# State-space layer: the second half of the input projection moved ahead of the sum over states of chunk 5 on TensorE

### What is the reference?

```python
xr = x @ in_proj_w.T + in_proj_b
x_in, res = jnp.split(xr, 2, axis=-1)
xc = silu(causal_conv(x_in, conv_w) + conv_b)
delta, Bp, Cp = jnp.split(xc @ x_proj_w.T + x_proj_b, [64, 80], axis=-1)
delta = softplus(delta @ dt_proj_w.T + dt_proj_b)
dA = jnp.exp(delta[..., None] * A)                       # 16 states
dBu = delta[..., None] * Bp[:, :, None, :] * xc[..., None]
_, ys = jax.lax.associative_scan(op, (dA, dBu), axis=1)  # h = dA * h + dBu
y = (ys * Cp[:, :, None, :]).sum(-1) + xc * D_param
y = y * silu(res)
return y @ out_proj_w.T + out_proj_b + (x @ skip_proj_w.T + skip_proj_b)
```

### What does the change do?

In `step` of TensorE's program, the call of the second half of the input projection (`project_in(g + 2, par, 1)`, chunk 6) stands ahead of `reduce(g, 5, par)` instead of behind it. The first half, in chunk 5, stays behind `reduce(g, 4, par)`. It acts in the six groups 0 to 5, that project a group ahead.

```diff
@@ -1922,6 +1922,8 @@
                         skip(g, par, 1)
                     if turn_next and c == AT_TURN:
                         turn(g + 2)
+                    if turn_next and c == AT_IN + 1:
+                        project_in(g + 2, par, 1)
                     if c > 0:
                         reduce(g, c - 1, par)
                     if more and c == AT_RANK:
@@ -1933,8 +1935,8 @@
                             pe.wait_ge(resid3_ready, g)
                         skip(g, par, 0)
                     if turn_next:
-                        if AT_IN <= c < AT_IN + 2:
-                            project_in(g + 2, par, c - AT_IN)
+                        if c == AT_IN:
+                            project_in(g + 2, par, 0)
                         if c == AT_CONV:
                             convolve(g + 2, (0,))
                     if not more:
```

### What did one profiled run look like?

One profiled execution on the slowest core, in us unless ns is written; L12 is line 12 of the kernel. 1 busy time (PEld: TensorE's weight loads), 2 busy tenths in 40 slices (PEclk: granted clock), 3 DMA queues, 4 the chain that ended last, 5 costly groups with the idle time before them and its releaser, 6 DMA issues. The chain is left out here.

```text
span 743.2 us, 12680 instructions
## 1 busy us (share of the span) xinstructions
PE 662.8 (89%) x4153; PEld 482.3 (65%) x4153; DVE 508.4 (68%) x1319; ACT 370.8 (50%) x839; POOL 295.4 (40%) x249
## 2 busy tenths in 40 slices
PE   7799999998999998999996689899899985888785
PEld 5578888886566698999994556566566562444343
DVE  0678888887551225444215779999999999975986
ACT  0366676775311112222212666866866864724774
POOL 0011111110016103211211059889888886850526
PEclk9999999999999999999998899999999998998999
DMA  9900000000316137678624202202202202000003
GB/s 255 348 9 1 0 0 0 0 1 26 104 52 215 31 89 283 209 237 273 219 105 115 100 2 101 100 2 101 100 0 101 100 1 100 1 0 1 0 2 99
DMA packets 21007, 64.80 MB, mean 87 GB/s; under 512 B 4287, under 2 KB 12643, under 8 KB 16995
## 3 DMA queue, kind: packets, MB, share of 16 engines
q1 hardware_dynamic: 18851, 58.48, 23.3%
q0 software_dynamic: 2112, 5.77, 2.5%
HBM read 57.53 MB, written 6.70 MB: 86 GB/s over the span
## 5 line engine op out<-in xcount | busy, mean ns | idle before, releaser
L1368 DVE TENSOR_TENSOR_SCAN arena<-ps,arena 128x452 f32<-128x452 f32 x128 | 133.7, 1087 | 7.0 <-ACT ps L833 2.2
L531 POOL TENSOR_TENSOR arena<-arena 128x904 f32<-128x904 f32 x64 | 124.5, 1946 | 32.9 <-DVE arena L1368 28.6
L833 ACT ACTIVATE ps<-arena,sh_w 128x448 f32<-128x448 f32 x128 | 78.9, 631 | 57.5 <-DVE arena L1368 57.2
L1694 PE MATMUL ps<-work,arena 128*128 128x128 f32 x704 | 82.7, 276 | 2.5 <-DMA arena<-in_ex_w 2.5
L606 ACT ACTIVATE work<-ps,work 113x113 f32<-113x113 f32 x256 | 68.4, 395 | 31.0 <-DVE work L975 31.0
L1694 PEld LDWEIGHTS ps<-work,arena 128*128 128x128 f32 x704 | 80.9, 192 | 3.3 <-ACT work L680 2.8
L1358 DVE TENSOR_TENSOR arena<-arena,ps 128x904 f32<-128x904 f32 x64 | 69.0, 1079 | 10.2 <-PE ps L1867 10.1
L975 DVE CUSTOM_DVE_ANT_0 ps<-ps,const 113x113 f32<-113x113 f32 x256 | 60.5, 315 | 14.4 <-PE ps L1493 14.4
L470 POOL TENSOR_TENSOR xT<-work 128x452 f32<-128x452 f32 x16 | 15.1, 942 | 136.1 <-DVE work L961 136.1
L577 POOL DMA_INDIRECT answers_e<-work,slot_token x22 | 21.5, 979 | 116.3 <-DVE work L1145 116.0
L1885 PE MATMUL ps<-arena,const 128*128 128x452 f32 x96 | 43.5, 576 | 13.0 <-POOL arena L531 13.0
(11 more groups left out here) (269 smaller groups left out, 1350.0 us busy)
## 6 DMA issues: line engine op xcount, KB each, us to landing
arena<-in_ex_w SPq DMA_DIRECT2D x22, 1024.0 KB, 5.4
arena<-c_rows SPq DMA_DIRECT2D x8, 1808.0 KB, 6.5
arena<-in_ex_w SPq DMA_DIRECT2D x8, 512.0 KB, 7.6
rows_in<-xn SPq DMA_DIRECT2D x4, 448.0 KB
xn<-answers_e SPq DMA_DIRECT2D x4, 448.0 KB
out<-resid SPq DMA_DIRECT2D x8, 224.0 KB
arena<-in_patches SPq DMA_DIRECT2D x3, 576.0 KB, 6.1
sh_w<-in_sh_w SPq DMA_DIRECT2D x1, 1536.0 KB, 12.0
```

Source lines behind the costliest of these rows:

```text
L531: pool.tensor_tensor(read[kp], state[kp], c_all[par][:, 2 * c:2 * c + 2, :].unsqueeze(2).broadcast_to([P, 2, KT, N]), ALU.mult)\
L833: act.activation(decay_ps(n)[:, :, 1:], delta[par].rearrange("p k (b s) -> p (k b) s", b=GB)[:, :, 1:], ACT.Exp, scale=a_neg[:, 2 * c + n: ...
L1368: dve.tensor_tensor_scan(state[kp][:, n].rearrange("p k s -> p (k s)"), decay_ps(n).rearrange("p q s -> p (q s)"), drive[kp][:, n].rearran ...
L1694: last = pe.matmul(ps[:, bank, m * ETILE:(m + 1) * ETILE], held, xgT[par][:, k, :], start=k == 0, stop=k == KT - 1, skip_group_check=True)
```

### How fast was the old version?

| | |
|---|---|
| median of 3 runs | 747.88 us (744.7 to 751.26) |
| profiled execution, its own time | 745.19 us |
| its span in the trace | 743.2 us |
| TensorE busy | 662.8 us (89%) |
| VectorE busy | 508.4 us (68%) |
| ScalarE busy | 370.8 us (50%) |
| GpSimd busy | 295.4 us (40%) |
| mean granted TensorE clock | 0.971 of full |

### What was expected?

VectorE was taken to set the pace, busy 26.49 of 28.20 us per group. From 747.9 us, about 1.9 (of 1.2 to 2.4 in all) was taken off, giving 746.0 us, range 742.5 to 750.0.

### Did it help?

The kernel needs nearly the same time, 0.42% less.

| | before | changed |
|---|---|---|
| median of 20 runs each | 746.31 us (743.42 to 753.21) | 742.98 us (739.05 to 748.87) |
| ratio, with its 95% interval | | 0.9958 [0.9939, 0.9977] |
| profiled execution, its own time | 745.19 us | 744.67 us |
| its span | 743.2 us | 742.7 us |

The ratio means 0.42% of 746.31, or 3.1 us less, with an interval from 1.7 to 4.6 us; the two medians themselves lie 3.3 us apart. The kernel is faster, by well under 1%. The two profiled executions lie only 0.5 us apart, so the spans do not show where the time went; the stretches inside do.

What follows compares the result with a forecast made beforehand.

Steps and rivals of the forecast that it cites:

- Only a wait of VectorE can be won, since it sets the pace.: In one group of two sequences, VectorE is busy 26.49 of 28.20 us, with under two microseconds of waiting per group.
- The projection fills the hole ahead of the sum of chunk 5, and the drive's wait of 0.64 us goes.: Chunk 6 on TensorE: projection (1.69 us) fills a 0.96 us idle; next group's chunk 0 spread up to 0.9 us earlier.
- The gate of the old group then meets a new wait and takes back part: Gate after reduce(7): its earliest start is about 546.9 to 547.1, leaving 0.2 to 0.4 us gain per group.
- GpSimd's product of chunk 7 might be held up by the later sum.: Product needs reduce(5) out of its buffer; if done near 543, not 541.8, 0.5 us a group lost, kernel 751 us.

### Why was the prediction right, and which term was mis-sized?

The change puts eight matmuls of the input projection ahead of a sum that waits for GpSimd, in six of the eight groups. The prediction was 746.0 us, within 742.5 to 750.0; measured was 742.98 us beside 746.31 us, ratio 0.9958 [0.9939, 0.9977], or 3.1 us less (1.7 to 4.6). Below, the six-group stretch is the time from a scan early in the first of these groups to the gate that ends the sixth, in the traces.

- *Only a wait of VectorE can be won, since it sets the pace.* Right that TensorE does not set it. With the eight matmuls left out altogether the kernel took 743.12 us and the six-group stretch 158.09 us, the same as with them in their new place, though TensorE was busy 24.66 instead of 25.97 us of each 27.8. The Trainium skill ("Perfetto Trace Analysis", section "Identifying the Most-Contended Engine") says that the busy share of matmuls is not a good measure of how close TensorE is to its roofline. No run here measures that distance, but the share misleads about the pace too: TensorE's matmuls show 93% busy in a group (25.97 of 27.83 us) and eight of them could go without effect. VectorE does not set the pace alone either. In the changed kernel it is busy 26.57 of 27.83 us, and the gate that ends its group is held by GpSimd's pair sum as well, as told below.
- *The projection fills the hole ahead of the sum of chunk 5, and the drive's wait of 0.64 us goes.* Right: the drive that waited 0.64 us waits no more. This is the main cause of the result. TensorE executes its matmuls in the order of the program, so a sum that waited 0.71 us for GpSimd (0.96 us at its weight load) held the projection and the next group's spread of B behind it, and VectorE waited for that spread. Counted from the gate before it, the spread now comes 0.95 us earlier and the drive 0.73 us. The Trainium skill ("TensorE: Matmul & The Clock Gate", section "Step-by-step: what each phase is for") says that matmuls stay in program order, while weight loads may be pulled ahead. The trace agrees on the order: before, the eight matmuls ran at 541.04, behind the sum at 539.42, though their input had been there since before 536.83, when the first half ran. That the free place matters, and not only the way out of the spread's path, is shown by the kernel with the projection moved later: 754.25 us, ratio 1.007, a wait of 1.75 us at the next drive.
- *The gate of the old group then meets a new wait and takes back part, so that 0.2 to 0.4 us a group stay, 1.2 to 2.4 us in all.* This is the term that was mis-sized, and it left out one of two limits. In the trace 0.59 us stay in the first group (its wait was 0.87 us and is 0.25 us) and 0.37 to 0.40 us in each of the others, 2.56 us over the six (160.65 to 158.09 us), where the middle of the forecast was 1.9. Part of the difference is that the six waits before were 4.24 us and not six times 0.64. The other part is that the gate came at the early end of what was foreseen: the forecast had it at 546.9 at the earliest, and 27.83 us behind the gate before it (519.05) is 546.88.
  The limit that was foreseen did act. GpSimd's pair sum of chunk 7 stands 25.47 us behind the gate before it in both kernels, in the same group, as the change doesn't touch it, and in the changed kernel the sum on TensorE and the gate follow its end at once. But no wait shows at the gate, as a second limit ends at the same moment: the drive of chunk 1 waits 0.19 to 0.57 us for a spread that stands behind the convolution, and the convolution behind the sum of chunk 6, which waits for GpSimd. I had followed the pair sum to the gate, but not the spread that comes before it. With the convolution moved out of the way the drive lost its wait and the gate waited 0.27 us, at the same period of 27.8 us. Only in the sixth group was the spread the limit alone: there that move took the period from 27.71 to 27.35 us.
- *GpSimd's product of chunk 7 might be held up by the later sum.* It was not. It waits 0.28 us for the scan, as before, and the sum, from 542.01 for 1.68 us, is over some 0.7 us ahead of it (544.41). The forecast had the sum done near 541.8 in the timeline of the kernel before, which is where it ended, counted from the gate.

Of the 3.0 us between 746.0 and 742.98, 1.6 are the starting point: 747.88 us, the median of three runs, lay that much above the median of twenty. Another 0.7 is the mis-sized term (2.56 instead of 1.9), and the remaining 0.8 is not resolved by these runs.

Moving the first half of the projection alone gave nothing (748.06 us, ratio 1.0018 [0.9983, 1.0053]): its input comes later than what the sum waits for, so it waited 0.99 us itself. Not tried was work that is ready early put in a hole behind which nobody waits, so the claim that such a move wins nothing is argued, not shown. The six-group stretch accounts for 2.56 us of the measured 3.1, and lies within its interval; the difference of 0.5 us is not resolved.

### What carries over to other kernels?

On an engine that runs in order, look for a wait that holds up work which is ready, and ask who waits behind it: moving ready work ahead of the waiting instruction is worth at most the wait of the engine that sets the pace, 0.64 us in a typical group here, of which 0.40 us stayed. Then follow every consumer for the next few steps, not only the last one in the chain: the gain ends at the first of several limits that lie close together, here two that ended within 0.1 us of each other in all but the sixth group. Where spans differ by run-to-run noise of several microseconds, measure from an event ahead of the first edited place to one behind the last, and not by adding up waits: with the first half moved alone the wait of the drive of the next group's chunk 0 fell from 0.64 to 0.54 us and no time was won.

### What was unexpected of the hardware?

The six-group stretch repeats far more closely than the kernel: 160.65 us in two different kernels and 158.09 us in two others, to the hundredth, while single executions of one kernel differ by up to 10 us (743.42 to 753.21). In the profiled executions the opening scan itself falls between 442.94 and 446.24 us.

In three of the six traces the granted clock fell for about 3 us at a place in the scans where the others held it. In the kernel with the convolution moved it was 0.56 from 505.0 to 508.5 us, after five microseconds in which TensorE was busy for 4.93. In the kernel before it was 0.60 from 648.0 to 651.6 us, and in the changed kernel, with the same program there, 1.00; in the 3.5 us ahead of that stretch TensorE was busy for 2.38 in both. With only the first half moved it was 0.53 from 650.6 to 654.1 us. Each of these figures is a mean of a stretch in which the clock lay partly at the lower of its two levels, 1.2 GHz, and partly at 2.4 GHz. What brought the clock down stays open. The price at VectorE was one wait for a spread each, of 0.68, 1.36 and 1.49 us, as large as what the change wins in two to four groups, so such a dip has to be looked for before two profiles are subtracted.
